# Attention scores of 192 rows: two quads in one step, their 64-row tails in the two halves of the partitions

**Trace summary.** How to read it: one execution, slowest core, us unless ns; L and a number is a source line. 1 busy time by engine, 2 the same in 40 slices (tenths; PEclk the granted TensorE clock), 3 DMA queues, 4 the chain that set the end, 5 groups by cost and what they waited for, 6 DMA issues and landing times.

```text
span 874.1 us, 16507 instructions
## 1 busy us (share of the span) xinstructions
PE 792.7 (91%) x6000; PEld 716.2 (82%) x6000; DVE 534.2 (61%) x1404; ACT 475.8 (54%) x1292; POOL 275.1 (31%) x483
## 2 busy tenths in 40 slices
PE   0398999999999999998388799999989999999998
PEld 0298999999999999997367688888888898888987
DVE  4855545546454545426587688765677766775565
ACT  2155444444544454543078488997635575666654
POOL 6363020201111110202133745555376053070060
PEclk9989999999999999999699699999999999999999
DMA  8253333241413142333402002000040000100000
GB/s 254 90 118 73 73 82 74 72 84 55 93 55 86 34 109 47 73 82 73 137 1 64 2 1 65 1 20 2 15 124 8 1 19 3 35 0 1 18 2 18
DMA packets 37505, 47.32 MB, mean 54 GB/s; under 512 B 4721, under 2 KB 32497, under 8 KB 37425
## 3 DMA queue, kind: packets, MB, share of 16 engines
q1 hardware_dynamic: 34608, 42.03, 19.1%
q0 software_dynamic: 944, 2.16, 1.0%
q10 hardware_dynamic: 1872, 2.08, 0.9%
HBM read 30.53 MB, written 15.73 MB: 53 GB/s over the span
## 4 chain that ended last, share of the span: by engine, by line
PE 37%; DVE 5%; POOL 4%; DMA 2%; ACT 2%; issue 1%; SPq 0%; ACTq 0%; DVEq 0%; POOLq 0%
PE mix_ring L1320 11%; PE mix_scores L1335 7%; PE mix_scores L1336 3%; PE mix_ring L1262 2%; PE mix_ring L1211 2%; PE mix_ring L1233 2%; PE mix_ring L1274 2%; PE mix_scores L1200 1%; PE mix_ring L1173 1%; POOL mix_bias_part L1142 1%; DMA mix_stage<-in_w 1%; PE mix_ring L1224 1%; ACT mix_probs L1377 1%; POOL mix_bias_sum L1144 1%; DMA mix_w_out<-in_w_mix_out 1%
## 5 line engine op out<-in xcount | busy, mean ns | idle before, releaser
L454 POOL TENSOR_SCALAR attn_probs<-attn_probs,attn_inverse 128x128 f32<-128x128 f32 x128 | 47.8, 374 | 288.3 <-DVE attn_inverse L744 280.5
L1570 DVE TENSOR_TENSOR mix_hid_lo<-mix_gelu,mix_hid_hi 128x512 fp32r<-128x512 f32 x96 | 80.5, 840 | 68.2 <-ACT mix_hid_hi L1430 67.4
L1335 PE MATMUL mix_scores<-mix_w,mix_hid_hi 128*128 128x384 f32 x384 | 115.9, 359 | 0.4 <-DVE mix_hid_lo L1570 0.3
L1426 ACT ACTIVATE mix_gelu<-mix_ring,mix_b 128x512 f32<-128x512 f32 x96 | 65.7, 684 | 86.4 <-PE mix_ring L1320 79.6
L1336 PE MATMUL mix_scores<-mix_w,mix_hid_lo 128*128 128x192 f32 x384 | 96.5, 251 | 0.0
L1102 POOL TENSOR_SCALAR mix_probs<-mix_probs,mix_inverse 128x128 f32<-128x128 f32 x192 | 73.5, 403 | 65.9 <-DVE mix_inverse L1528 65.9
L613 ACT ACTIVATE attn_probs<-ps_scores,attn_neg_max 128x128 f32<-128x128 f32 x128 | 45.2, 366 | 77.8 <-DVE attn_neg_max L740 77.8
L1335 PEld LDWEIGHTS mix_scores<-mix_w,mix_hid_hi 128*128 128x128 f32 x384 | 72.2, 188 | 5.8 <-DVE mix_hid_lo L1570 1.6
L1336 PEld LDWEIGHTS mix_scores<-mix_w,mix_hid_lo 128*128 128x128 f32 x384 | 73.1, 190 | 3.3
L1377 ACT ACTIVATE mix_probs<-mix_scores,mix_neg_max 128x128 f32<-128x128 f32 x192 | 67.6, 389 | 1.9 <-DVE mix_neg_max L1520 1.8
L1142 POOL TENSOR_SCALAR mix_bias_part<-mix_b,mix_gates 128x192 f32<-128x192 f32 x64 | 38.4, 614 | 94.7 <-DVE mix_gates L1606 93.6
(11 more groups left out here) (292 smaller groups left out, 2373.7 us busy)
## 6 DMA issues: line engine op xcount, KB each, us to landing
v_rows<-attn_v_flat SPq DMA_DIRECT2D x16, 768.0 KB, 3.3
attn_v_rows<-v_rows SPq DMA_DIRECT2D x128, 96.0 KB, 3.7
mix_stage<-in_w SPq DMA_DIRECT2D x5, 576.0 KB, 5.8
mix_stage<-in_w SPq DMA_DIRECT2D x10, 192.0 KB, 3.2
mix_stage<-in_w SPq DMA_DIRECT2D x5, 384.0 KB, 4.3
attn_stage_main<-in_w_qkv SPq DMA_DIRECT2D x2, 768.0 KB, 6.8
h_rows<-hin SPq DMA_DIRECT2D x8, 192.0 KB, 2.0
mix_h<-h_rows SPq DMA_DIRECT2D x4, 384.0 KB, 4.9
```

The lines of the kernel that those rows point to most:

```text
L454: last = nc.gpsimd.tensor_scalar(probs[:, n, j, :], probs[:, n, j, :], inverse[:, n, j:j + 1], float(D) ** -0.5, ALU.mult, ALU.mult)
L1335: nc.tensor.matmul(ps_out[:, b, 0:2 * D], hid_hi[:, i % 3, tile], w2[:, c, :, :], start=c == 0, stop=False)
L1426: nc.scalar.activation(gelu[:, i % 2, :], ring[:, bank("L1", i), :], ACT.Gelu, bias=b1[:, f * HC + c:f * HC + c + 1]).then_inc(chunk_read, 1)
L1570: nc.vector.tensor_tensor(hid_lo[:, i % 3, :], gelu[:, i % 2, :], raw(hid_hi[:, i % 3, :]), ALU.subtract).then_inc(lo_ready, 1)
```

**Starting point.**

| | before |
|---|---|
| median of 3 runs | 874.78 us (873.38 to 875.99) |
| span of the profiled execution | 874.1 us |
| TensorE busy with matmuls | 792.7 us (91%) |
| VectorE / ScalarE / GpSimd busy | 534.2 / 475.8 / 275.1 us |
| attention, 204 to 380 us of the span: TensorE busy | 174.05 of 176.00 us, granted clock 1.00 |

**Computes.**

```python
def _L0_attn_ref(x, W_qkv, b_qkv, W_proj, b_proj):          # x: 16 x 128 x 192
    HIDDEN, HEADS = 192, 8
    b, n, c = x.shape
    qkv = x @ W_qkv + b_qkv
    q, k, v = jnp.split(qkv, 3, axis=-1)
    q = q.reshape(b, HEADS, n, HIDDEN)                      # a reshape without a transpose
    k = k.reshape(b, HEADS, n, HIDDEN)
    v = v.reshape(b, HEADS, n, HIDDEN)
    energy = jnp.einsum('bhqd,bhkd->bhqk', q, k)
    attn = jax.nn.softmax(energy, axis=-1) / jnp.float32(HIDDEN ** 0.5)
    out = jnp.einsum('bhal,bhlv->bhav', attn, v)
    return out.reshape(b, n, HEADS * HIDDEN) @ W_proj + b_proj

h = _L0_tok_ref(x, mask_BS_i1_0, ...)                        # embedding and layer norm
h = h + _L0_attn_ref(_layernorm(h), ...)                     # the stage of the change
h = h + _L0_ffn_ref(_layernorm(h), ...)                      # 12-head attention, dense layer, 4 experts
return h
```

**Modification.** One step now does the scores of two quads: the eight main products, then the eight tail products, quads alternating. The tails of even quads lie in partitions 0 to 63, those of odd quads in 64 to 127, and each product reads only its 64 rows; the upper halves are no longer cleared. ScalarE and VectorE copy each tail slot from the ring in two instructions, for the even and for the odd quads. TensorE's waits are gathered ahead of the pair: both outputs read, both earlier quads' exponentials done. In TURN the transposes X0 now stand ahead of S2.

```diff
--- before.py
+++ after.py
@@ -222,7 +222,7 @@
         xt_hi, xt_lo, xt_twin_hi, xt_twin_lo = (sb(n, [P, UT], F32R) for n in ("xt_hi", "xt_lo", "xt_twin_hi", "xt_twin_lo"))
 
         q_main, k_main = (sb(n, [P, UG, P]) for n in ("q_main", "k_main"))
-        q_tail, k_tail = (sb(n, [P, UG, P]) for n in ("q_tail", "k_tail"))
+        q_tail, k_tail = (sb(n, [P, QUADS // 2, QUAD, P]) for n in ("q_tail", "k_tail"))
         probs = sb("probs", [P, QUADS, QUAD, P])
         pt = sb("pt", [P, 2, QUAD, P])
         v_flat = sb("v_flat", [P, QKV])
@@ -255,7 +255,7 @@
         HIS_OF = {"X": 2}
         WAY_IN = " ".join(f"A{i}" for i in range(EMBED_PARTS)) + " N0 N1 N2 N3 N4 N5 X0 W0 V0 V1 V2 Q0 Q1 " + " ".join(f"A{EMBED_PARTS + i} Q{2 + 2 * i} Q{3 + 2 * i}" for i in range(EMBED_PARTS)) + " Q20 Q21 Q22 Q23"
 
-        TURN = """S0 +N0 +N1 S1 +N2 I0 V3 +N3 +N4 +N5 V4 I1 V5 T0 S2 +X0 S3 T1 I2 M0 R0 +Q0 I3 +Q1 -Z0 +Q2 +Q3 -Z1 +Q4 +Q5 -Z2 M1 R1 T2 T3 -Z3
+        TURN = """S0 +N0 +N1 S1 +N2 I0 V3 +N3 +N4 +N5 V4 I1 V5 T0 +X0 S2 S3 T1 I2 M0 R0 +Q0 I3 +Q1 -Z0 +Q2 +Q3 -Z1 +Q4 +Q5 -Z2 M1 R1 T2 T3 -Z3
                   +B0 +Q6 +Q7 +B1 +Q8 +Q9 -Z4 +B2 +Q10 +Q11 +V0 +V1 -Z5 +V2 O0 -Z6 O1 -Z7 O2 O3 F0 M2 R2 -Z8 -Z9 +Q12 +B3 +Q13 +Q14 +B4 +Q15 +Q16
                   +B5 +Q17 -Z10 M3 R3 -Z11 +Q18 +B6 +Q19 +Q20 +B7 +Q21 +Q22 +B8 +Q23 -Z12 -Z13 O4 -Z14 O5 O6 O7 -Z15 F1"""
         plan = lambda steps, more=True, first=(0, 0): plan_of(steps, SLOTS_OF, HIS_OF, {"M": "T", "V": "X", "Q": "X"}, more, first)
@@ -321,7 +321,7 @@
         pool_main = [sem(f"pool_main{i}") for i in range(3)]
         setup_step = Signal(sem("setup_step"), 0)
         emb_step = Signal(sem("emb_step"), 0)
-        biases_loaded, tails_padded = sem("biases_loaded"), sem("tails_padded")
+        biases_loaded = sem("biases_loaded")
         mix_raw, mix_half = sb("mix_raw", [P, 2, 3 * D]), sb("mix_half", [P, 3 * D], F32R)
         mix_loaded, mix_hi_ready = sem("mix_loaded"), sem("mix_hi_ready")
         dve_step = Signal(sem("dve_step"), NORM_STEPS, NORM_STEPS)
@@ -429,9 +429,6 @@
             nc.gpsimd.affine_select(out=keep["ident"][:, :], in_=keep["ident"][:, :], compare_op=ALU.not_equal,
                                     fill=1.0, base=0, pattern=[[-1, P]], channel_multiplier=1).then_inc(ident_ready, 1)
             weight_lows(W_V)
-            for tail in (q_tail, k_tail):
-                nc.gpsimd.memset(tail[TAIL:P, :, :], 0.0).then_inc(tails_padded, 1)
-            pool.wait_ge(tails_padded, 2)
             weight_lows(W_K)
             for unit in range(2, UNITS):
                 gather(unit)
@@ -504,19 +501,23 @@
                 last.then_inc(ring_filled.sem, 1)
 
             def scores(turn, n, slot, hi, source):
+
+                if n % 2:
+                    return
                 if n == 0:
                     wait_emptied(pe, turn, -1)
-                    if turn == 0:
-                        pe.wait_ge(tails_padded, 2)
-                if n < UNIT:
-                    pe.wait_ge(out_read.sem, out_read.at(turn, n - UNIT))
-                pe.wait_ge(exps_ready.sem, exps_ready.at(turn, n - 2))
-                groups = range(n * QUAD, (n + 1) * QUAD)
-                for j, g in enumerate(groups):
-                    nc.tensor.matmul(ps_scores[:, n % 2, j, :], q_main[:, g, :], k_main[:, g, :], start=j == 0, stop=False)
-                for j, g in enumerate(groups):
-                    last = nc.tensor.matmul(ps_scores[:, n % 2, j, :], q_tail[:, g, :], k_tail[:, g, :], start=False, stop=j == QUAD - 1)
-                last.then_inc(scored.sem, 1)
+                    pe.wait_ge(out_read.sem, out_read.at(turn, -1))
+                pe.wait_ge(exps_ready.sem, exps_ready.at(turn, n - 1))
+                for quad in (n, n + 1):
+                    for j in range(QUAD):
+                        g = quad * QUAD + j
+                        nc.tensor.matmul(ps_scores[:, quad % 2, j, :], q_main[:, g, :], k_main[:, g, :], start=j == 0, stop=False)
+                for j in range(QUAD):
+                    for quad in (n, n + 1):
+                        half = slice(quad % 2 * TAIL, (quad % 2 + 1) * TAIL)
+                        last = nc.tensor.matmul(ps_scores[:, quad % 2, j, :], q_tail[half, n // 2, j, :], k_tail[half, n // 2, j, :], start=False, stop=j == QUAD - 1)
+                        if j == QUAD - 1:
+                            last.then_inc(scored.sem, 1)
 
             def turn_probs(turn, n, slot, hi, source):
                 pe.wait_ge(probs_ready.sem, probs_ready.at(turn, n))
@@ -566,9 +567,16 @@
 
             return tensor[:, :, c * GROUP:(c + 1) * GROUP]
 
-        def from_ring(slot, half=None):
-            part = slice(0, P) if half is None else slice(half * TAIL, (half + 1) * TAIL)
-            return ring[part, bank(slot), 0:UT].rearrange("p (g t) -> p g t", t=GROUP)
+        def from_ring(slot):
+            return ring[:, bank(slot), 0:UT].rearrange("p (g t) -> p g t", t=GROUP)
+
+        def tail_of(tensor, c, odd_quads):
+
+            return tensor[odd_quads * TAIL:(odd_quads + 1) * TAIL, :, :, c * GROUP:(c + 1) * GROUP]
+
+        def tail_in_ring(slot, half, odd_quads):
+            rows = ring[half * TAIL:(half + 1) * TAIL, bank(slot), 0:UT].rearrange("p (n o j t) -> p n o j t", o=2, j=QUAD, t=GROUP)
+            return rows[:, :, odd_quads]
 
         def o_place(n, tails):
 
@@ -603,7 +611,8 @@
                 if main is not None:
                     last = nc.scalar.activation(spread(k_main if is_k else q_main, main), from_ring(slot), ACT.Identity, bias=bias)
                 else:
-                    last = nc.scalar.activation(spread((k_tail if is_k else q_tail)[0:TAIL], pair), from_ring(slot, 0), ACT.Identity, bias=bias[0:TAIL, :])
+                    for odd_quads in range(2):
+                        last = nc.scalar.activation(tail_of(k_tail if is_k else q_tail, pair, odd_quads), tail_in_ring(slot, 0, odd_quads), ACT.Identity, bias=bias[0:TAIL, :])
                 last.then_inc(emptied["act"].sem, 1)
 
             def exps(turn, n, slot, hi, source):
@@ -720,8 +729,9 @@
                 if main is not None:
                     return
                 dve.wait_ge(ring_filled.sem, ring_filled.at(turn, slot))
-                nc.vector.tensor_scalar(spread((k_tail if is_k else q_tail)[0:TAIL], pair + 1), from_ring(slot, 1), bias[TAIL:P, :], None,
-                                        ALU.add).then_inc(emptied["dve"].sem, 1)
+                for odd_quads in range(2):
+                    last = nc.vector.tensor_scalar(tail_of(k_tail if is_k else q_tail, pair + 1, odd_quads), tail_in_ring(slot, 1, odd_quads), bias[TAIL:P, :], None, ALU.add)
+                last.then_inc(emptied["dve"].sem, 1)
 
             def biased_v(turn, i, slot, hi, source):
                 b, s = divmod(i, VCUTS)
```

**Predicted.** TensorE was taken to bound the kernel in the attention; the second pair's end moves from 215.55 to about 217.4, 1.8 us a turn, perhaps 0.2 more, over eight turns about 14 us: 888 us, range 878 to 898.

**Outcome.** The edit cost 2.6% of the run time.

The changed kernel takes 896.8 us (median; 896.5 to 899.7) where the kernel before took 874.6 us in the same comparison: a ratio of 1.026, 95% interval 1.024 to 1.028. It is 22 us slower.

The account below looks back on a forecast made before the run.

Parts of the forecast that it names:

- The wait for the outputs: At a turn's first scores: TensorE waits until VectorE has read both outputs, 204.01 instead of 203.38, costing 0.65 us.
- The gain of the side-by-side tails: In the scores: sixteen tail records at 80 ns take 1.28 us instead of 1.78, saving 1.0 us a turn.
- The chain from the first quad's scores: Scores at 207.1 instead of 205.16, row maximum 1.95 us later, transposed probabilities at 212.95 instead of 211.04.
- The transposes of the next input (X0): Transposes of the normalised rows, now ahead of the second pair of scores: about 0.45 us.
- The strongest way to the other side: Score chain does not hold TensorE; tails halve (14.3 us), only the output wait is paid (5.2 us): 866 us; faster 0.10.
- The split copies: Split evictions of the tails, with the later exponentials: may add 0.2 us a turn.

**Why the prediction was right on the direction, and what it missed.**

**The main cause.** The change makes the first two quads of a turn one step of TensorE. Their scores then start only when VectorE has read both outputs of the turn before, and the first quad is scored only together with the second; its softmax comes later by as much, and TensorE, which before waited 0.49 us for it, waits 2.06 us. In four of six turns of the profiled execution TensorE's clock also fell to its lower level for about 3 us behind this idle time. With the first two quads scored apart again and each waiting only for its own output, and all else as changed, the kernel took 881.0 us instead of 896.8: 15.8 of the lost 22.2 us.

The runs form a ladder. It gives the length of one turn from its first scores to the next turn's, at full clock:

| kernel | one turn | step | six turns together |
|---|---|---|---|
| before | 46.19 us | | |
| new layout, quads one by one, old order | 46.72 us | +0.53 | +3.2 us |
| and the last two quads as a pair, X0 ahead of it | 46.97 us | +0.25 | +1.5 us |
| and the first two as a pair, waits taken quad by quad | 47.87 us | +0.90 | +5.4 us |
| and the waits gathered: the changed kernel | 48.83 us | +0.96 | +5.8 us |
| and the clock, in four of the six turns | 50.4 us | +1.57 | +6.2 us |

The last row is a turn with the low clock. The last column adds up to 22.1 us; the six turns from the second to the seventh measured 299.20 - 277.18 = 22.0 us. Each step is what it cost on top of the ones above it.

**The forecast of a slower kernel, 888 us with 878 to 898, was right, for the reason given, but 9 us too low in its centre.** It had 1.8 us in a turn, with perhaps 0.2 more that its sum left out; it was 2.64 at full clock and 3.67 in the mean. It took this eight times, but only six turns lost so much: the first lost 0.63 us, and the stretch from the last turn's scores to the end lost nothing (485.9 us before, 485.3 after). Two errors of opposite sign so brought the total nearer than the single turn was: that part is luck.

**What it missed: the clock.** It reckoned every turn at full clock, and judged the longer wait only by its length. The trace of the changed kernel shows TensorE busy 1.68 of 4 us around the wait and then a granted clock of 0.54 and 0.61 in two windows of 2 us, where sixteen main records took 3.17 us instead of 1.88. With TensorE kept busy in the wait by 16 useless transposes the clock stayed at 1.00 in these turns and the whole was 892.1 us, 4.7 us less, the six turns 6.2 us less. Why it fell in four turns of six behind the same wait is open. The Trainium skill, in "TensorE: Matmul & The Clock Gate", section "HAM oscillation — how this bites in real kernels", describes a like pattern, there with waits for transfers: waits between bursts of matmuls let the clock gate close, and the next burst starts at the half rate. The trace agrees on the order of events, here behind a wait of 2.06 us.

**The wait for the outputs** was put at 0.65 us, the end of VectorE's read. It was 0.89 us from the end of the projection to the first scores (209.17, that is 207.87 and 1.30 as before, to 210.06), of which 0.72 us show as idle. The read itself starts and lasts about as before; the rest is the way from VectorE's end at 209.80 to TensorE's start at 210.06, which was left out. Waiting for each output only where its bank is written took 0.96 us off the turn.

**The gain of the side-by-side tails** was put too low, and a price beside it was not seen. The forecast took 80 ns a record from strips of 32 rows, 1.28 us for sixteen; they took 1.09 us. But the main products ahead of them took 1.95 us instead of 1.78 (1.88 in the second pair, which follows without a wait), so the pair took 3.04 us and the forecast 3.06: two misses that cancel. What lies behind is that sixteen records side by side take as long as eight 64-row records alone, 1.09 us. The halving is complete, and each change between 128-row and 64-row products costs about 0.19 us, 0.39 there and back: the two distances at a change are 205 and 213 ns where the others are 112. The kernel before with nothing but its tail operands cut to 64 rows took 882.8 us instead of 875.7, the first two quads of a turn 4.24 us instead of 3.57. The Trainium skill, in "TensorEngine Tiling (Array Packing)", section "Key Properties", states that changing the tiling mode drains TensorE. The trace agrees that a change costs time, 0.19 us each; that it is a drain it does not show.

**The chain from the first quad's scores** was foreseen nearly as it came: the first quad's transposed probabilities 9.57 us after the end of the output projection, measured 9.71 (209.17 to 218.88). What follows them was put too low. The transposes of the next input (X0), put at 0.45 us, took 1.08 (219.79 to 220.87) in a turn where the clock fell, 0.88 in one at full clock, with a wait for VectorE's rows and one for a bank.

**The strongest way to the other side**, that the score chain does not hold TensorE and only the wait for the outputs is paid, did not come: with the first wait taken away, each quad waiting only for its own output, the kernel still took 888.0 us.

**The split copies** of the tails were charged, together with the later exponentials, at 0.2 us a turn. ScalarE is busy 16.9 us longer over the whole. But a turn is 46.72 us with the new layout, its split copies and every quad scored alone, and 46.71 us in the kernel before with nothing but its tail operands cut to 64 rows, so the copies cost nothing that shows. What remains there is the order of the softmax work: the transposes of the third quad's probabilities start 8.02 us after those of the second in the changed kernel and 7.69 in the kernel before. That ScalarE's exponentials of both quads now stand in one block ahead of its copies from the ring is a reading of its timeline; no run took it apart.

**What to carry to other kernels.**

Packing work for the tensor engine into larger steps saves its own time only; the first half's consumers now start when the second half is done. Where the engine already waits for that chain, the delay is paid in full and outweighs the saving: here about 1.0 us a turn (an estimate: two pairs at 2.97 us instead of 3.57, less 0.1 us each for the change behind them) against 0.9 us of wait at the scores and 1.6 us more of it at the probabilities. Gather waits only as far as the instruction that needs them, and count a wait of 2 us as more than 2 us, because the clock may fall behind it.

**What the runs showed of the hardware.**

- Useless matmuls in a wait of 2.06 us shortened the kernel: the granted clock stayed at 1.00 where it otherwise fell to 0.54 and 0.61 for about 3 us, 1.6 us a turn. With the same wait the clock fell in four of six turns of the changed kernel, in three of six with the pair's waits taken quad by quad, and in all six with the changed order on tails padded to 128 rows. In the last turn it fell behind a wait of 2.80 us in one kernel and stayed at 1.00 behind 2.79 us in another. So it can't be read from the wait alone.
- Going from 128-row to 64-row products and back costs TensorE about 0.39 us: a group of eight records behind such a change takes 1.09 us, where eight records of 128 rows without a change take 0.89. Only the two distances at a change are longer, 205 and 213 ns, the others are 112 ns for either kind. It shows in the distance between starts and not as idle time.
- Two 64-row products in the two halves of the partitions, written to different banks, run fully side by side: sixteen records in 1.09 us, as eight alone.
